# One pre-norm transformer layer on one core: the last group's order on PE, the last half's order on DVE, and Silu in the last feed-forward

## The chip, the core and the metric

The kernel runs on one core of a Trainium2 chip. A core has a matrix engine (PE, whose weight loads the profile lists as PEld), a vector engine (DVE), an activation engine (ACT), a general one (POOL) and a sync engine (SP) that here only issues DMAs. Each engine works through its own instructions in order; they wait for each other through semaphores. The metric is device time in microseconds (us) of one execution; smaller is better. The profile of one execution gives the span from first to last instruction.

## What is computed

Four sequences (B = 4) of T = 512 rows and D = 128 columns, 16 heads of 8, a hidden width of 384:

```python
x = L0_attn_X                                            # (4, 512, 128)
x = x + attention(layernorm(x), W_q, W_k, W_v, W_o)      # rotary q and k, causal softmax, scale 8**-0.5
x = x + ffn(layernorm(x), w_gate, w_up, w_down)

def ffn(x, w_gate, w_up, w_down):                        # int weights times 1/127
    gate = einsum('bsd,hd->bsh', x, wg); up = einsum('bsd,hd->bsh', x, wu)
    return einsum('bsh,dh->bsd', silu(gate) * up, wd)
```

## The kernel before

The four sequences go through one software pipeline. Attention works in 16 units: four heads (a group, g = 0 to 3) of one sequence. For a unit, PE first computes scores with queries on the partitions (`nat_step`, L208 and L213), DVE reduces them to row maxima (L514), and the maxima become rows of q by way of POOL, PE, ACT and a DMA. Then PE computes the same scores the other way round, keys on the partitions (`st_step`, L226): ten steps `i` per unit, which go in turn into two PSUM banks `st0` and `st1`. Steps 0 to 3 are one matmul of 512 columns, 4 to 7 are 384 + 128, and 8 and 9 are 256 + 256. ACT takes the exp of each step out of its bank (`exp_step`, L794), after which the bank is free for step i + 2. POOL sets the causal zeros (`causal`, L955) in three jobs of one, two and two operations, which wait for the fourth, eighth and tenth exp. PE then multiplies with the values in blocks of 128 keys, `kb` (`pv_step`, L240; the weights are 128x32, one of four heads to each quarter of the columns). A value product waits for its mask.

The order on each engine is written out by hand. A unit has `POS` = 11 places `p`; a score step of the unit sits at each place from `ST_AT` = 7 on, and goes on in the places of the next unit. At place 8 (`PV_AT`) stand the value products of the unit before.

The last unit (sequence 3, g = 3) has no successor. So that its end is short, the work of the last sequence from group 2's values on is split into two halves of 256 query rows. `pv_half(g, half, kb)` (L256) does one piece of a value product: half 0 goes to bank `o`, half 1 to bank `nat0`. At place 8 of the last unit all six pieces of group 2 stand together, behind score steps 0 and 1 (the loop starts at score step 0 in place 7). Score steps 2 to 9 and group 3's value products follow. Then, for each half: DVE turns the result back to rows (`turn`, L584), divides by the softmax sum, turns it to columns (`turn_back`, L601), PE multiplies with W_o (L479; between the halves stand eight matmuls without use, L419), and DVE adds x and takes statistics (`add_half`, L737 and L521), aggregates them (`measure`, L531), POOL makes the inverse root `rstd2` (L980, L982), DVE centres (`centre_half`, L537), and PE transposes (L472). ACT copies the transpose to SBUF (L798).

The feed-forward of a half has NC = 3 chunks of 128 hidden rows. For each, PE computes gate and up (L494) into one bank, ACT a Tanh of half the gate (L923), and DVE silu(gate) * up in two operations: (tanh + 1) * gate (L776), and half of that times up (L779). PE's down products (L501) follow for half 0 after all gates and ups, then for half 1; DVE adds x2 (L784) and SP stores each half (L1150). The order of this part on DVE is:

```python
            turn_back(late, n + 1)
            add_half(1)
            centre_half(0)
            measure(1)
            centre_half(1)
```

Of the kernel before, what the change touches and what calls it, by code (L numbers as in the profile page):

```python
# [5 lines left out]
B, T, D = 4, 512, 128  # L6
H, DH = 16, 8
P = 128
# [22 lines left out]
NN, NS = len(NAT), len(STS)  # L31
# [9 lines left out]
NAT_SEQ = [k % NAT_BANKS for k in range(G * NN)]  # L41
ST_SEQ = [i % ST_BANKS for _ in range(G) for i in range(NS)]
PLACE = {(a, kb): (n, c) for n, pieces in enumerate(STS) for a, kb, c in pieces}
WARM = [14, 8, 12, 0]
POS = 11
HB, HT = NB // 2, T // 2
SQ = T // 32
# [7 lines left out]
ST_AT = 7  # L55
PV_AT = 8
PV_ORDER = (0, 1, 3, 2)
MAX_AT = 2


def turned_at(p):

    if p >= ST_AT:
        return 0, p - ST_AT
    return (1, p + POS - ST_AT) if p + POS - ST_AT < NS else None
# [22 lines left out]
def layer_kernel(nc, X_d, w_proj_d, w_ffn_d, ident_d, const_d, out_d):  # L88
    F32, BF16, I32 = mybir.dt.float32, mybir.dt.bfloat16, mybir.dt.int32
    ALU, ACT, AX = mybir.AluOpType, mybir.ActivationFunctionType, mybir.AxisListType  # L90
# [7 lines left out]
    with ctx:  # L98
        def sb(name, shape, dt=F32):
            return ctx.enter_context(nc.sbuf_tensor(name, shape, dt))  # L100

        def sem(name):
            return ctx.enter_context(nc.semaphore(name))

        def bank(name):
            return ctx.enter_context(nc.psum_tensor(name, [P, T], F32))
# [9 lines left out]
        minus, zeros = sb("minus", [P, T], BF16), sb("zeros", [P, T], BF16)  # L116
# [6 lines left out]
        rot = sb("rot", [P, 4, T])  # L123
# [17 lines left out]
        x2, xn2, xn2T = sb("x2", [P, NB, D]), sb("xn2", [P, NB, D]), sb("xn2T", [P, T])  # L141
        th, gated = sb("th", [P, T]), sb("gated", [P, T])
        hT = sb("hT", [P, NC, T])

        nat_b = [bank(f"nat{n}") for n in range(NAT_BANKS)]
        st_b = [bank(f"st{n}") for n in range(ST_BANKS)]
# [4 lines left out]
        gu_b = [(m_b[1], m_b[0], nat_b[0]), (nat_b[1], st_b[0], st_b[1])]  # L151
# [27 lines left out]
        gated_done, h_done, y_done = sem("gated_done"), sem("h_done"), sem("y_done")  # L179
        dve_in = sem("dve_in")  # L180

        act_in, pick_set = sem("act_in"), sem("pick_set")
        exp_done, mtc_done, xtc_done, vc_done = sem("exp_done"), sem("mtc_done"), sem("xtc_done"), sem("vc_done")
        x2tc_done, tanh_done = sem("x2tc_done"), sem("tanh_done")
# [13 lines left out]
        def _(pe):  # L198
# [48 lines left out]
            def pv_half(g, half, kb):  # L247

                pe.wait_ge(mask_done, (B * G - G + g) * MASKS + {0: 1, 1: 2, 3: 3, 2: 5}[kb])
                if g == 2 and kb == 0:  # L250
                    pe.wait_ge(ot_done, 2 * L + 1)
                lo, hi = max(P * kb, HT * half), HT * half + HT
                for a in range(UH):
                    n, c = PLACE[a, kb]
                    c += lo - P * kb
                    mm = pe.matmul((o_b, late_b)[half][32 * a:32 * a + 32, lo:hi], v_aug[:, kb, UH * g + a, :],  # L256
                                   pT[:, g % 2, n, c:c + hi - lo], start=(g == 2 and kb == 0),
                                   stop=(g == 3 and kb == (1, 2)[half]), skip_group_check=True)
                if kb == 2 and g == 2 or g == 3 and kb == (1, 2)[half]:
                    mm.then_inc(pv_done, 1)  # L260
# [24 lines left out]
            def values(b):  # L285

                if b:
                    pe.wait_ge(vc_done, b)
                for i in range(NB):
                    mm = pe.matmul(m_b[0][:, P * i:P * i + P], xnT[:, b, P * i:P * i + P], w_proj[:, 4, :],  # L290
                                   start=True, stop=True)
                mm.then_inc(v_done, 1)
# [27 lines left out]
            def body(b, first, last):  # L320
                for g in range(G):
                    u = b * G + g
                    for p in range(POS):
# [11 lines left out]
                        if first and g == 3 and p == 0:  # L335
                            pe.wait_ge(const_done, 3)
                        if p == MAX_AT:

# [53 lines left out]
                        if g >= 2 and first:  # L392
                            if p == PE_AT["xn_T"]:
                                xn_T(g)
                            if p == PE_AT["v"]:
                                pe.wait_ge(mtc_done, u + 1)
                                pe.wait_ge(xtc_done, g + 1)
                                values(g)
                        if turned_at(p):
                            back_, i = turned_at(p)  # L400
                            if not back_:
                                st_step(u, b, g, i)
                            elif not (first and g == 0):
                                st_step(u - 1, b, (g - 1) % G, i)
                        if p == PV_AT and last and g == 3:
                            for kb in PV_ORDER:
                                for half in range(2):
                                    if P * kb < HT * (half + 1):
                                        pv_half(2, half, kb)
                        elif p == PV_AT and not (first and g == 0):  # L410
                            if first and g == 1:
                                keep_warm(3, o_b)
                            for kb in PV_ORDER:
                                pv_step(u - 1, (g - 1) % G, kb, b - 1 if g == 0 else b, first if g else False)

            def keep_warm(n, out):

                for i in range(WARM[n]):
                    pe.matmul(out[:, :], minus[:, 0:P], minus[:, :], start=True, stop=True)  # L419
# [40 lines left out]
            body(B - 1, False, True)  # L460


            for i in range(POS - ST_AT, NS):
                st_step(B * G - 1, L, G - 1, i)
            for half in range(2):
                for kb in PV_ORDER:
                    if P * kb < HT * (half + 1):
# [39 lines left out]
        def _(dve):  # L507
# [90 lines left out]
            def turn_back(k, n):  # L598

                dve.wait_ge(onat_done, n)  # L600
                dve.transpose(oT[:, 32 * k.start:32 * k.stop],  # L601
                              o_nat[:, k, :, :, :].rearrange("p k t s e -> p (k t s e)")).then_inc(oT_done, 1)
# [122 lines left out]
            def half_of(t, half):  # L725
                return t[:, HT * half:HT * half + HT]

            def blocks(half):
                return slice(HB * half, HB * half + HB)

            early, late = slice(0, SQ // 2), slice(SQ // 2, SQ)
            n = 2 * L + 2
            def add_half(half):

                k = HB * half
                dve.wait_ge(wo_done, L + half + 1)
                dve.tensor_tensor(x2[:, blocks(half), :].rearrange("p i d -> p (i d)"), wo_b[half][:, 0:HT],  # L737
                                  x_sb[:, NB * L + k:NB * L + k + HB, :].rearrange("p i d -> p (i d)"),
                                  ALU.add).then_inc(x2_done, 1)
                dve.wait_ge(x2_done, L + half + 1)  # L740
                spread(lambda i: x2[:, k + i, :], lambda i: stats2[:, k + i, :], ln2, HB)
# [5 lines left out]
            def centre_half(half):  # L747
                k = HB * half
                dve.wait_ge(rs2_done, 2 * (L + half) + 2)
                centre(lambda i: xn2[:, k + i, :], lambda i: x2[:, k + i, :], lambda i: mean_var2[:, k + i, :],  # L750
                       lambda i: rstd2[:, k + i:k + i + 1], xn2_done, HB)
# [12 lines left out]
            invert(1, late, n + 1)  # L764
            divide(1, late, n + 1)
            turn_back(late, n + 1)
            add_half(1)
            centre_half(0)
            measure(1)
            centre_half(1)  # L770
            for half in range(2):
                for c in range(NC):
                    n = NC * (L + half) + c + 1
                    th_h, gu = half_of(rot[:, c, :], half), gu_b[half][c]
                    dve.wait_ge(tanh_done, n)
                    dve.scalar_tensor_tensor(th_h, th_h, 1.0, gu[:, 0:HT], ALU.add,  # L776
                                             ALU.mult).then_inc(gated_done, 1)
                    dve.wait_ge(gated_done, n)
                    dve.scalar_tensor_tensor(half_of(hT[:, c, :], half), th_h, 0.5, gu[:, HT:T], ALU.mult,  # L779
                                             ALU.mult).then_inc(h_done, 1)  # L780
            for half in range(2):
                dve.wait_ge(down_done, L + half + 1)
                y = x2[:, blocks(half), :].rearrange("p i d -> p (i d)")
# [4 lines left out]
        def _(act):  # L788
# [7 lines left out]
            def copy_out(dst, src, wait, n, done):  # L796
                act.wait_ge(wait, n)
                act.activation(dst, src, ACT.Copy).then_inc(done, 1)  # L798
# [78 lines left out]
            for t, both in enumerate(terms):  # L877
                for w in range(2):
                    to = pick[:, w, both[w], :, :].rearrange("p a (s c) -> p a s c", s=2)
                    last = act.activation(to[:, :, :, DH * t:DH * t + DH], heads_i, ACT.Copy)  # L880
# [32 lines left out]
            def half_of(t, half):  # L913
                return t[:, HT * half:HT * half + HT]

            copy_out(half_of(xn2T, 0), x2t_b[0][:, 0:HT], x2t_done, L + 1, x2tc_done)
            for half in range(2):
                for c in range(NC):
                    if half == 0 and c == NC - 1:
                        copy_out(half_of(xn2T, 1), x2t_b[1][:, 0:HT], x2t_done, L + 2, x2tc_done)  # L920
                    n = NC * (L + half) + c + 1
                    act.wait_ge(gu_done, 2 * n)
                    act.activation(half_of(rot[:, c, :], half), gu_b[half][c][:, 0:HT], ACT.Tanh,  # L923
                                   scale=0.5).then_inc(tanh_done, 1)


        @block.gpsimd
# [265 lines left out]
```

## Time and profile before

| what | us |
|---|---|
| device time, median of 3 runs | 230.22 (230.12 to 230.25) |
| the profiled execution's own time | 228.72 |
| its span | 227.0 |
| busy: PE / DVE / ACT / POOL | 199.6 / 166.7 / 126.1 / 115.1 |

The granted TensorE clock is 1.0 over the whole span. The span is cut off at the first and last instruction, so it is shorter than the execution. A row of a timeline gives the start and the length in us; the length runs to the end of the last of the operations that are put together, and operations of one engine can overlap. What stands in square brackets is how long the engine was idle before, and on whom it waited. PE's ends are modelled, its starts are recorded.

### The profile page before, as it was taken

The numbers are of one execution on the slowest core, as the hardware profiler recorded it, in microseconds if no ns is written. First come the engines' busy times: TensorE is split into PE (matmuls) and PEld (weight loads), VectorE is DVE, ScalarE is ACT, GpSimd is POOL, SyncE is SP. The second block draws the span as 40 slices with busy tenths as digits, with TensorE's granted clock in tenths as the row PEclk, the third lists the DMA queues.
The fourth block names the chain that finished last, engine by engine and source line by source line (L and its number), as shares of the span: only waits on it lengthen the run. The fifth ranks groups of instructions, "written<-read, shape, count | busy, mean of one in ns | idle before, by whom it ended". The sixth has DMA issues, their size and how long they took to land.

```text
span 227.0 us, 4271 instructions
## 1 busy us (share of the span) xinstructions
PE 199.6 (88%) x1566; PEld 109.6 (48%) x1566; DVE 166.7 (73%) x360; ACT 126.1 (56%) x250; POOL 115.1 (51%) x213
## 2 busy tenths in 40 slices
PE   6666877777999989999999899999998999998595
PEld 2232533344556445544854455447444554554284
DVE  2358999784395988978789889687769887523673
ACT  8437229384284785854546848455548383755030
POOL 7765357888552978722329787223234341334200
PEclk9999999999999999999999999999999999999999
DMA  6904760308411123092042131821330000010001
GB/s 160 316 7 125 188 109 0 141 6 218 66 50 27 38 39 141 32 221 34 20 103 56 20 142 51 205 32 31 93 74 4 3 2 3 2 46 3 0 0 46
DMA packets 16789, 16.19 MB, mean 71 GB/s; under 512 B 1889, under 2 KB 15425, under 8 KB 16769
## 3 DMA queue, kind: packets, MB, share of 16 engines
q1 hardware_dynamic: 16769, 15.93, 27.7%
q8 instruction: 12, 0.20, 0.4%
q14 instruction: 8, 0.07, 0.1%
HBM read 8.59 MB, written 6.95 MB: 68 GB/s over the span
## 4 chain that ended last, share of the span: by engine, by line
PE 47%; DVE 23%; DMA 10%; POOL 7%; ACT 6%; issue 3%; SPq 1%; POOLq 0%; DVEq 0%; ACTq 0%
PE o L240 11%; DVE m_row L514 11%; PE st L226 7%; PE nat L213 6%; DMA kx<-k_scr 5%; PE nat L208 4%; PE misc L315 4%; ACT pT L794 4%; PE misc L307 3%; PE misc L282 3%; DMA k_scr<-parts 3%; ACT parts L817 2%; DVE stats L521 2%; PE misc L297 1%; DVE rot L576 1%
## 5 line engine op out<-in xcount | busy, mean ns | idle before, releaser
L514 DVE TENSOR_REDUCE m_row<-nat 128x1 f32<-128x512 f32 (+3 forms) x176 | 103.6, 633 | 24.0 <-PE nat L213 23.6
L794 ACT ACTIVATE pT<-st 128x512 f32<-128x512 f32 x160 | 90.0, 594 | 50.4 <-PE st L226 50.1
L226 PE MATMUL st<-qx,kx 128*128 128x512 bf16 (+3 forms) x256 | 60.8, 301 | 4.0 <-ACT pT L794 3.2
L213 PE MATMUL nat<-kx,qx 128*128 128x512 bf16 (+3 forms) x256 | 62.7, 299 | 0.0
L955 POOL TENSOR_SCALAR_AFFINE_SELECT pT<-pT 128x512 f32<-128x512 f32 (+1 forms) x80 | 41.5, 544 | 26.8 <-ACT pT L794 26.8
L208 PE MATMUL nat<-mask,ident 128*128 128x128 bf16 (+2 forms) x176 | 43.1, 245 | 5.3 <-DVE m_row L514 3.5
L226 PEld LDWEIGHTS st<-qx,kx 128*128 128x128 bf16 x256 | 21.3, 97 | 25.9 <-ACT pT L794 15.0
L240 PE MATMUL o<-pT,v_aug 128*32 128x512 f32 (+3 forms) x448 | 33.1, 436 | 0.0
L208 PEld LDWEIGHTS nat<-mask,ident 128*128 128x128 bf16 x176 | 17.1, 97 | 25.8 <-DVE m_row L514 10.2
L213 PEld LDWEIGHTS nat<-kx,qx 128*128 128x128 bf16 x256 | 23.7, 98 | 9.3 <-issue 1.7
L941 POOL CAST m_pad<-m_row 128x16 bf16<-128x16 f32 x16 | 3.8, 237 | 45.5 <-DVE m_row L514 45.5
L240 PEld LDWEIGHTS o<-pT,v_aug 128*32 128x32 f32 x448 | 12.5, 109 | 19.2 <-issue 16.5
L307 PE MATMUL misc<-xn2T,w_ffn 128*128 128x512 f32 x36 | 18.8, 605 | 0.0
L817 ACT ACTIVATE parts<-rest 128x512 bf16<-128x512 f32 x16 | 9.9, 627 | 15.5 <-POOL rest L969 7.2
L584 DVE STREAM_TRANSPOSE o_tok<-o 128x512 f32<-128x512 f32 (+1 forms) x8 | 5.4, 678 | 9.5 <-PE o L256 6.2
L419 PE MATMUL nat<-minus 128*128 128x512 bf16 x34 | 9.7, 444 | 1.9 <-POOL minus L1013 1.9
L282 PE MATMUL misc<-xnT,w_proj 128*128 128x512 f32 x20 | 10.1, 601 | 0.8 <-ACT xnT L798 0.8
L315 PE MATMUL misc<-w_ffn,hT 128*128 128x128 f32 x72 | 10.3, 279 | 0.1
L576 DVE TENSOR_TENSOR rot<-misc,const 128x512 f32<-128x512 f32 x10 | 6.9, 687 | 3.8 <-PE misc L282 3.7
L315 PEld LDWEIGHTS misc<-w_ffn,hT 128*128 128x128 f32 x72 | 9.3, 191 | 0.8 <-DVE hT L633 0.4
L991 POOL TENSOR_SCALAR xn<-x_sb,mean_var,rstd 128x128 f32<-128x128 f32 x12 | 9.4, 795 | 0.1
L838 ACT ACTIVATE th<-misc 128x512 f32<-128x512 f32 x9 | 5.4, 595 | 7.0 <-PE misc L307 7.0
(107 smaller groups left out, 221.0 us busy)
## 6 DMA issues: line engine op xcount, KB each, us to landing
qx<-q_scr SPq DMA_DIRECT2D x9, 192.0 KB
kx<-k_scr SPq DMA_DIRECT2D x9, 192.0 KB
q_scr<-parts SPq DMA_DIRECT2D x3, 384.0 KB, 2.4
k_scr<-parts SPq DMA_DIRECT2D x3, 384.0 KB, 2.6
qx<-q_scr SPq DMA_DIRECT2D x3, 384.0 KB
kx<-k_scr SPq DMA_DIRECT2D x3, 384.0 KB
x_sb<-in_x SPq DMA_DIRECT2D x1, 768.0 KB, 7.7
q_scr<-parts SPq DMA_DIRECT2D x3, 256.0 KB, 2.6
```

The lines of the kernel that those rows point to most:

```text
L208: pe.matmul(o3[:, :, P * j:w], ident16[:, :], mask16[:, :].unsqueeze(1).broadcast_to([P, n, P]) if n > 1 else mask16[:, :].unsqueeze(1), s ...
L213: mm = pe.matmul(o3[:, a, :], qx[:, h, P * j:P * j + P], kx[:, h, 0:w], start=False, stop=True, skip_group_check=True)
L226: mm = pe.matmul(st_b[ST_SEQ[g * NS + i]][:, c:c + T - P * kb], kx[:, h, P * kb:P * kb + P], qx[:, h, P * kb:T], start=True, stop=True)
L240: mm = pe.matmul(o_b[32 * a:32 * a + 32, P * kb:T], v_aug[:, kb, UH * g + a, :], pT[:, g % 2, n, c:c + T - P * kb], start=(g % 2 == 0 and ...
L282: pe.matmul(m_b[(LATER_BANK if b else PROJ_BANK)[n]][:, :], w_proj[:, n, :], xnT[:, b, :], start=True, stop=True).then_inc(proj_done, 1)
L307: pe.matmul(m_b[n][:, :], w_ffn[:, n, P * c:P * c + P], xn2T[:, :], start=True, stop=True).then_inc(gu_done, 1)
L315: mm = pe.matmul(m_b[1][:, P * i:P * i + P], hT[:, c, P * i:P * i + P], w_ffn[:, 2, P * c:P * c + P], start=(c == 0), stop=(c == NC - 1))
L419: pe.matmul(out[:, :], minus[:, 0:P], minus[:, :], start=True, stop=True)
L514: dve.reduce_max(m_row[:, g % 2, NB * a0 + j:NB * (a0 + n - 1) + j + 1:NB], nat_b[NAT_SEQ[g * NN + i]][:, 0:n * w].rearrange("p (a k) -> p ...
L794: act.activation(pT[:, g % 2, i, 0:w], st_b[ST_SEQ[g * NS + i]][:, 0:w], ACT.Exp, scale=SCALE).then_inc(exp_done, 1)
L817: act.activation(parts[:, w, n, :], rest[:, w, :], ACT.Copy).then_inc(done, 1)
L955: pool.affine_select(out=v, in_=v, compare_op=ALU.is_ge, fill=0.0, base=0, pattern=[[0, hi - lo], [1, P]], channel_multiplier=-1).then_inc ...
```

## The change

There are three edits, all behind the start of the last unit's value products.

One: in the last unit the six pieces of group 2's value products no longer stand together. A table gives them an order, first both pieces of half 0, and ahead of each stands one score step, 1 to 6. Steps 7 to 9 follow. Two: DVE's `centre_half(0)` stands ahead of `add_half(1)`. Three: in the last feed-forward ACT computes Silu of the gate, and DVE one product with up per chunk. A Silu of one column stands ahead of ACT's copy of the first transpose. `WARM` gets a fifth entry that nothing uses.

```diff
+LAST_PV = ((0, 0), (0, 1), (1, 0), (1, 1), (1, 3), (1, 2))
...
+                        if last and g == 3 and p > PV_AT:
+                            continue
+                        if turned_at(p) and not (last and g == 3 and p == PV_AT):
...
                         if p == PV_AT and last and g == 3:
-                            for kb in PV_ORDER:
-                                for half in range(2):
-                                    if P * kb < HT * (half + 1):
-                                        pv_half(2, half, kb)
+                            for n, (half, kb) in enumerate(LAST_PV):
+                                st_step(u, b, g, PV_AT - ST_AT + n)
+                                pv_half(2, half, kb)
...
-            for i in range(POS - ST_AT, NS):
+            for i in range(PV_AT - ST_AT + len(LAST_PV), NS):
                 st_step(B * G - 1, L, G - 1, i)
...
             turn_back(late, n + 1)
+            centre_half(0)
             add_half(1)
-            centre_half(0)
             measure(1)
...
-                    dve.scalar_tensor_tensor(th_h, th_h, 1.0, gu[:, 0:HT], ALU.add,
-                                             ALU.mult).then_inc(gated_done, 1)
-                    dve.wait_ge(gated_done, n)
-                    dve.scalar_tensor_tensor(half_of(hT[:, c, :], half), th_h, 0.5, gu[:, HT:T], ALU.mult,
-                                             ALU.mult).then_inc(h_done, 1)
+                    dve.tensor_tensor(half_of(hT[:, c, :], half), th_h, gu[:, HT:T], ALU.mult).then_inc(h_done, 1)
...
+            act.wait_ge(act_in, 1)
+            act.activation(silu_first[:, :], zeros[:, 0:1], ACT.Silu)
             copy_out(half_of(xn2T, 0), x2t_b[0][:, 0:HT], x2t_done, L + 1, x2tc_done)
...
-                    act.activation(half_of(rot[:, c, :], half), gu_b[half][c][:, 0:HT], ACT.Tanh,
-                                   scale=0.5).then_inc(tanh_done, 1)
+                    act.activation(half_of(rot[:, c, :], half), gu_b[half][c][:, 0:HT],
+                                   ACT.Silu).then_inc(tanh_done, 1)
```

On PE, at the last unit's value products (`st0`, `st1` are the score banks, `o` and `nat0` the banks of the two halves), stood before:

```order
L226 MATMUL st0<-qx,kx 128x512
L226 MATMUL st1<-qx,kx 128x512
L256 MATMUL o<-pT,v_aug 32x256 x4
L256 MATMUL nat0<-pT,v_aug 32x256 x4
L256 MATMUL o<-pT,v_aug 32x128 x4
L256 MATMUL nat0<-pT,v_aug 32x256 x4
L256 MATMUL nat0<-pT,v_aug 32x128 x4
L256 MATMUL nat0<-pT,v_aug 32x256 x4
L226 MATMUL st0<-qx,kx 128x512
```

and now (the lines are three further down in the file):

```order
L229 MATMUL st0<-qx,kx 128x512
L229 MATMUL st1<-qx,kx 128x512
L259 MATMUL o<-pT,v_aug 32x256 x4
L229 MATMUL st0<-qx,kx 128x512
L259 MATMUL o<-pT,v_aug 32x128 x4
L229 MATMUL st1<-qx,kx 128x512
L259 MATMUL nat0<-pT,v_aug 32x256 x4
L229 MATMUL st0<-qx,kx 128x384
L229 MATMUL st0<-qx,kx 128x128
L259 MATMUL nat0<-pT,v_aug 32x256 x4
L229 MATMUL st1<-qx,kx 128x384
L229 MATMUL st1<-qx,kx 128x128
```

Score steps 2 to 6 moved in between the pieces; step 6 and the last piece stand behind these rows in the same way.

On DVE, behind the division of the second half, stood before:

```order
L601 STREAM_TRANSPOSE oT<-o_nat 128x256
L737 TENSOR_TENSOR x<-st,x_sb 128x256
L521 BN_STATS stats<-x 128x6 x2
L537 TENSOR_SCALAR xn<-x,mean_var,rstd 128x128 x2
L531 BN_AGGR mean_var<-stats 128x2 x2
L537 TENSOR_SCALAR xn<-x,mean_var,rstd 128x128 x2
L776 SCALAR_TENSOR_TENSOR rot<-rot,misc 128x256
L779 SCALAR_TENSOR_TENSOR hT<-rot,misc 128x256
```

and now:

```order
L606 STREAM_TRANSPOSE oT<-o_nat 128x256
L542 TENSOR_SCALAR xn<-x,mean_var,rstd 128x128 x2
L742 TENSOR_TENSOR x<-st,x_sb 128x256
L526 BN_STATS stats<-x 128x6 x2
L536 BN_AGGR mean_var<-stats 128x2 x2
L542 TENSOR_SCALAR xn<-x,mean_var,rstd 128x128 x2
L781 TENSOR_TENSOR hT<-rot,misc 128x256 x2
```

The first half's two centrings moved ahead of the second half's sum and statistics, and each chunk has one operation.

On ACT, the end of the program is now:

```order
L795 ACTIVATE pT<-st 128x512 x14
L919 ACT_TABLE_LOAD
L919 ACTIVATE silu_first<-zeros 128x1
L799 ACTIVATE xn2T<-nat 128x256
L927 ACTIVATE rot<-misc 128x256 x2
L799 ACTIVATE xn2T<-o 128x256
L927 ACTIVATE rot<-nat 128x256 x2
```

The second and third of these rows are new; the table load is the only one behind the one at the start of the program.

## Rows read from the trace of the kernel before

**Rows 1.** The page, part 4: the chain's shares by engine.

```profile
PE 47%; DVE 23%; DMA 10%; POOL 7%; ACT 6%; issue 3%; SPq 1%; POOLq 0%; DVEq 0%; ACTq 0%
```

**Rows 2.** Timeline, PE: start, length, line, tiles, shape, count; last unit's values.

```profile
200.22 0.38 PE L226 MATMUL st<-qx,kx 128*128 128x512 bf16 x1
200.52 0.64 PE L256 MATMUL o<-pT,v_aug 128*32 128x256 f32 x8
...
200.98 0.61 PE L256 MATMUL nat<-pT,v_aug 128*32 128x256 f32 x8
201.41 0.40 PE L256 MATMUL o<-pT,v_aug 128*32 128x128 f32 x8
...
202.50 0.40 PE L256 MATMUL nat<-pT,v_aug 128*32 128x256 f32 x4
...
202.83 0.60 PE L226 MATMUL st<-qx,kx 128*128 128x512 bf16 x2
...
203.91 0.39 PE L226 MATMUL st<-qx,kx 128*128 128x384 bf16 x2 [0.47 <-ACT pT L794]
```

**Rows 3.** Timeline, ACT, POOL and DVE over the last unit's exps.

```profile
200.41 1.09 ACT L794 ACTIVATE pT<-st 128x512 f32<-128x512 f32 x2 [0.29 <-PE st L226]
203.25 4.33 ACT L794 ACTIVATE pT<-st 128x512 f32<-128x512 f32 x8 [1.75 <-PE st L226]
...
205.91 0.59 ACT L794 ACTIVATE pT<-st 128x512 f32<-128x512 f32 x1
...
206.57 0.63 POOL L955 TENSOR_SCALAR_AFFINE_SELECT pT<-pT 128x512 f32<-128x512 f32 x1 [1.53 <-ACT pT L794]
...
207.81 0.45 DVE L584 STREAM_TRANSPOSE o_tok<-o 128x256 f32<-128x256 f32 x1 [6.20 <-PE o L256]
```

**Rows 4.** Timeline, PE, from the output product of half 1 on.

```profile
212.45 0.71 PE L479 MATMUL st<-w_proj,oT 128*128 128x128 f32 x4 [0.61 <-DVE oT L601]
214.71 0.44 PE L472 MATMUL nat<-ident,xn 128*128 128x128 f32 x2 [1.54 <-DVE xn L537]
215.62 1.99 PE L494 MATMUL misc<-xn2T,w_ffn 128*128 128x256 f32 x8 [0.47 <-ACT xn2T L798]
217.45 0.38 PE L472 MATMUL o<-ident,xn 128*128 128x128 f32 x2
...
221.12 1.50 PE L501 MATMUL nat<-w_ffn,hT 128*128 128x128 f32 x12
222.67 1.60 PE L501 MATMUL o<-w_ffn,hT 128*128 128x128 f32 x12
```

**Rows 5.** Timeline, DVE and POOL, from the first half's statistics on.

```profile
210.61 0.49 DVE L521 BATCH_NORM_STATS2 stats<-x 128x6 f32<-128x128 f32 x2
211.21 0.25 DVE L531 BATCH_NORM_AGGREGATE mean_var<-stats 128x2 f32<-128x6 f32 x2
...
211.85 0.73 POOL L982 TENSOR_TENSOR rstd<-rstd,power 128x2 f32<-128x2 f32 x1
...
213.66 0.49 DVE L521 BATCH_NORM_STATS2 stats<-x 128x6 f32<-128x128 f32 x2
214.06 0.59 DVE L537 TENSOR_SCALAR xn<-x,mean_var,rstd 128x128 f32<-128x128 f32 x2
214.56 0.24 DVE L531 BATCH_NORM_AGGREGATE mean_var<-stats 128x2 f32<-128x6 f32 x2
215.95 0.60 DVE L537 TENSOR_SCALAR xn<-x,mean_var,rstd 128x128 f32<-128x128 f32 x2 [1.14 <-POOL rstd L982]
...
222.19 0.42 DVE L779 SCALAR_TENSOR_TENSOR hT<-rot,st 128x256 f32<-128x256 f32 x1
```

**Rows 6.** Timeline, ACT: the table load at the start, and the last feed-forward.

```profile
0.78 1.28 ACT L871 ACT_TABLE_LOAD   x1 [0.78 <-PEq L1186]
...
215.18 0.38 ACT L798 ACTIVATE xn2T<-nat 128x256 f32<-128x256 f32 x1 [7.59 <-PE nat L472]
...
221.32 0.38 ACT L923 ACTIVATE rot<-st 128x256 f32<-128x256 f32 x1 [0.48 <-PE st L494]
```

More of the change, by code:

```diff
@@ L43 @@
 PLACE = {(a, kb): (n, c) for n, pieces in enumerate(STS) for a, kb, c in pieces}
-WARM = [14, 8, 12, 0]
+WARM = [14, 8, 12, 0, 2]
 POS = 11
@@ L143, in layer_kernel @@
         hT = sb("hT", [P, NC, T])
+        silu_first = sb("silu_first", [P, 1])
         nat_b = [bank(f"nat{n}") for n in range(NAT_BANKS)]
@@ L398, in body @@
                                 values(g)
-                        if turned_at(p):
+                        if last and g == 3 and p > PV_AT:
+                            continue
+                        if turned_at(p) and not (last and g == 3 and p == PV_AT):
                             back_, i = turned_at(p)
```

## The prediction

> **What bounds the kernel now.** I read the page's chain first, and of it only the end: all three edits lie in the last 27 us, and the instruction order of everything before 200 us is the same. The whole chain is 47% PE and 23% DVE [rows 1]; no engine bounds this end alone, so I followed it in order of time. It has three stretches.
>
> Stretch one, 200.0 to 207.8 us. PE puts scores 0 and 1 of the last group into the two score banks, then does all value products of group 2 for 2.3 us, and only at 202.83 gives score 2 [rows 2]. ACT has done its two exps by then and stands idle for 1.75 us; then come eight exps in 4.33 us [rows 3]. POOL starts the mask on exp 7 (the eighth) at 206.57, and the first half's value products, kb 1 among them, wait for it; DVE turns their result at 207.81 [rows 3]. So the start of exp 7, 205.91, sets all that follows. The eight are not held by ACT: two exps in a row start 0.49 apart, but the two banks go round in 1.08 us (score 2 at 202.83, score 4 in the same bank at 203.91), 0.54 per score [rows 2, 3].
>
> Stretch two, 207.8 to 215.6: a single chain through DVE. DVE has the first half's centring queued behind the second half's sum and statistics. Its rstd is ready at 212.58 (211.85 + 0.73), its centring starts at 214.06, and PE stands idle 1.54 us before it can transpose at 214.71 [rows 4, 5].
>
> Stretch three, 215.6 to the end. PE does gates and ups back to back: first of them at 215.62, the second half's transpose at 217.45, first down half at 221.12, and at 222.67 the last down half. DVE does two operations of 0.42 per chunk; the last ends at 222.61 [rows 4, 5]. The twelve down products of half one take 1.50, of which the last's 0.28 could overlap by 0.17 with a next one, as they do among themselves, so PE's slot is free at 221.12 + 1.50 - 0.17 = 222.45; it waits 0.21 for DVE.
>
> **Edit 1, value products in six pieces.** Work stays the same; what is added is changes of PE between 128x128 and 128x32 weights. Before, there is one change in and one out. In, score 1 at 200.22 to the first value product at 200.52: 0.31 (unrounded), where 0.22 is a 512-column score's own time (a pair takes 0.60 where one takes 0.38), so 0.09 more. Out: the last four products start at 202.50, the score at 202.83: 0.33 instead of 0.22, so 0.11 more [rows 2]. A 256-column piece takes 0.46 from a change (200.52 to 200.98), a 128-column piece half of the 0.43 of one without a change (200.98 to 201.41), plus 0.02 for the start: 0.24. Scores of 384+128 columns count 0.23 (their two starts are 0.17 apart, and the second has 128 columns).
>
> From one score to the next across a piece of 256: 0.22 + 0.09 + 0.46 + 0.11 = 0.88 (0.89 after the split scores); across a piece of 128: 0.66 (0.68). Score 1 starts at 200.22. Score 2: 201.10; it needs exp 0 out of its bank, 200.41 + 0.60 = 201.01 plus 0.06, so PE sets it by 0.03. Score 3: 201.76. Score 4: 202.64. Score 5: 203.53. Score 6: 204.21. Score 7: 205.10; from score 3 on the exps are well out of the banks. Exp 7 starts 0.43 after its score (202.83 to 203.25): 205.53, against 205.91. Score 8 and 9 follow at 205.34 and 206.19 (exp 7 ends 206.13, plus 0.06), 0.37 before their times. **Gain 0.37 us** of an idle time of 1.75. The rest goes to ten more changes (1.0 us), and to the interleave making PE the bound, 4.9 us for six scores and pieces, where ACT would need 3.2. POOL's masks, the value products of group 3 and DVE's turn all follow exp 7 and shift with it. The pieces wait for masks of group 2; the first stands where it stood and no other earlier by more than 0.02, so these waits pass as before.
>
> Bounds: if changes were free between two banks, exp 7 could come at exp 1 plus three rounds, 200.91 + 3 x 1.08 = 204.15, gain 1.75. If each of the twelve waited for the modelled end of the product before (0.38 instead of 0.31 and 0.33), 6 x 0.07 + 6 x 0.05 = 0.7 more, a loss of 0.35. I take the rows, since they show the very pair of instructions.
>
> The Trainium skill's "TensorEngine Tiling (Array Packing)", section "Tiling Modes", says that changing the tiling mode drains TensorE. The rows agree that a change costs something, but the next weights start before the modelled end of the last products (202.50 + 0.40 = 202.90, score at 202.83), so a full drain is not what they show; by the page's rule taken in full the first edit would be the loss of 0.35 above.
>
> **Edit 2, first half centred first.** Times here are those of before, so 0.37 has to come off each. The first half's two centrings now stand right behind the second half's turning back, for which PE waits until 212.45. They wait for rstd: 212.62 to 213.22 (0.60 for the two). The second half's sum behind them can't start before PE's output products end at 213.16 (212.45 + 0.71), so it is late by 0.02 at most [rows 4, 5]. PE can transpose at 213.22 + 0.06 = 213.28 instead of 214.71, 1.43 earlier. ACT's copy follows (idle by then), and gates start at 214.19. PE works through two chunks (215.62 to 217.45, 1.83) until 216.02, and then wants the transpose of half two. That one's chain: statistics end at 213.66 + 0.49 = 214.15, aggregation follows 0.10 behind as it did for half one (210.61 + 0.49 to 211.21), at 214.25 instead of 214.56, so all of it 0.31 earlier, and its centring, before 215.95 to 216.55, ends at 216.24 [rows 5]. So PE transposes at 216.30, not 216.02: a new wait of 0.28, which eats part of the 1.43. The stall becomes the second half's rstd. From 217.45 to 216.30 is 1.15; starting after a wait costs the pair 0.06 (0.44 against 0.38) [rows 4]. **Gain 1.09 us** at the first down half: 220.03.
>
> **Edit 3, Silu.** It removes six DVE operations of 0.42. PE's six chunks take 0.86 each and DVE's two operations 0.43 each, so both run at one pace; without Silu DVE would start its twelve after the second centring, 216.25 + 6 x 0.86 = 221.4, and PE's slot for the last half would be free at 222.45 - 1.09 = 221.36. With it, the last chunk's gate is ready at 221.32 - 1.09 = 220.23 on ACT (0.38, as Tanh), then 0.42 on DVE: 221.06 with 0.05 between them, 0.3 of slack [rows 6]. PE runs from one down half into the next: it saves the wait of 0.21 and the slow start of a product after a wait (1.60 against 1.50 for twelve) [rows 4]. **Gain 0.31 us**. Added are one table load of 1.28 and a Silu of one column on ACT, behind the last exp (207.58). ACT is idle until 215.18, 7.59 us, and now until 213.75 [rows 6]. Hidden with 4.8 us to spare; if it had no cover it would cost 1.3. Silu itself no row shows: from below it is the Copy of as many columns, also 0.38; from above it has 0.3 of slack at the end and 0.86 of pitch before it costs anything. Between those I take 0.38 since the Tanh it replaces is the same form of instruction; a gain below that has nothing to be gained by.
>
> The Trainium skill, "ScalarE: Activation LUTs", section "What ACT_TABLE_LOAD costs", gives 1283 ns for the load and about 1380 ns of drain. The 1.28 agrees with this trace's; by the page's sum 2.66 would still lie inside the idle time, and the time would be the same.
>
> **Sum.** 0.37 + 1.09 + 0.31 = 1.77 us. The profiled span goes from 227.0 to 225.2 and its execution from 228.72 to 226.95. The median of the runs shown is 230.22, 1.5 above the profiled one; the same 1.77 off it gives **228.4 us**.
>
> **Rivals.** (a) PE's changes are cheaper than the rows say when few products are queued (the second gap partly a fill that overlaps with the wait): up to 1.38 more, 227.1. For it: the score loop has slack from score 3 on. Against: the rows have 0.31 and 0.33 with nothing waited for.
> (b) Each change is a full drain, or PE's waits between pieces add to each: edit 1 gives -0.35, sum 1.05, 229.2. For it: after a wait a PE product starts slower, and the new order has a wait before each score. Against: the rows.
> (c) Only the tail pays or only part of the sum, because something not seen (the second half's root, the transposes) is late: with edit 2 at the 0.31 by which the second half's chain moves, 0.37 + 0.31 + 0.31 = 1.0, again 229.2.
> (d) Slower: ACT's Copy and Silu don't share a table, and ACT reloads between them. The stretch has copy, two Silus, copy, four Silus: three more loads of 1.28, all on the way from transpose to down product, 3.8 less 0.3 of slack, so 1.77 turns into -1.8: 232.0. It decides from two loads on. Against it: the instruction order shows a single further load, ahead of all of them.
> (e) The edit doesn't do what it says: were centring still late behind the sum, PE's idle 1.54 would stay. The order of DVE rules that out; it is in (c).
>
> **Chances.** Forecast (within 0.5 of 228.4) 0.80, (a) 0.07, (b) and (c) together 0.09, (d) 0.02, other 0.02. The range 227.7 to 229.2 leaves out most of (a), and (d). About 0.2% is what a measurement of this kernel can tell from no change, here 0.46 us: faster by more 0.94, within it 0.03, slower by more 0.03.
>
> **What the profile after should show.** ACT's idle time before the third exp of the last group falls from 1.75 to near 0, but exps 2 to 7 stand about 0.66 to 0.89 apart with idle time before each, waiting for PE. Score to score across a piece is 0.88 or 0.66. DVE's first turn is at 207.44. PE's idle time before the first transpose falls from 1.54 to 0.1, and a new one of about 0.28 on DVE stands before the second. The last two down halves follow each other with no wait; one table load stands between the last exp and the copy. I am wrong in edit 1 if scores are under 0.7 or over 1.0 apart across 256 columns, in edit 2 if PE transposes half two later than 0.9 us ahead of before (0.37 taken off), in edit 3 if a Silu takes over 0.7 or a second load stands on ACT.

## The result

| | us |
|---|---|
| changed kernel, median of 4 runs | 226.9 (226.71 to 227.18) |
| kernel before, median of 4 runs | 230.17 (228.4 to 230.25) |
| ratio | 0.988, 95% interval 0.983 to 0.993 |
| span of the profiled execution, changed / before | 225.3 / 227.0 |

The change gains 3.3 us where 1.77 were forecast, and 226.9 lies below the range of 227.7 to 229.2. The two profiled spans differ by 1.7, as forecast. So the page compared with the page fits and the time doesn't; the next parts are about what lies between.

The profile after, PE's timeline over the last unit's values, which answers to [rows 2]. Columns are start, length, line, tiles, shape, count:

```profile
200.28 0.38 PE L229 MATMUL st<-qx,kx 128*128 128x512 bf16 x1
200.59 0.64 PE L259 MATMUL o<-pT,v_aug 128*32 128x256 f32 x8
201.16 0.39 PE L229 MATMUL st<-qx,kx 128*128 128x512 bf16 x1
201.48 0.43 PE L259 MATMUL o<-pT,v_aug 128*32 128x128 f32 x8
201.84 0.39 PE L229 MATMUL st<-qx,kx 128*128 128x512 bf16 x1
202.16 0.64 PE L259 MATMUL nat<-pT,v_aug 128*32 128x256 f32 x8
202.73 0.39 PE L229 MATMUL st<-qx,kx 128*128 128x384 bf16 x2
```

Scores stand 0.88 (200.28 to 201.16), 0.68 and 0.89 apart, forecast 0.88, 0.66 and 0.88. ACT in the same stretch, with the table load, and for [rows 3] and [rows 6]:

```profile
200.48 2.38 ACT L795 ACTIVATE pT<-st 128x512 f32<-128x512 f32 x4 [0.29 <-PE st L229]
203.16 0.60 ACT L795 ACTIVATE pT<-st 128x512 f32<-128x512 f32 x1 [0.30 <-PE st L229]
204.05 1.28 ACT L795 ACTIVATE pT<-st 128x512 f32<-128x512 f32 x2 [0.30 <-PE st L229]
205.62 1.68 ACT L795 ACTIVATE pT<-st 128x512 f32<-128x512 f32 x3 [0.30 <-PE st L229]
207.32 1.28 ACT L919 ACT_TABLE_LOAD   x1
208.61 0.20 ACT L919 ACTIVATE silu_first<-zeros 128x1 f32<-128x1 bf16 x1
213.46 0.38 ACT L799 ACTIVATE xn2T<-nat 128x256 f32<-128x256 f32 x1 [4.64 <-PE nat L477]
215.06 0.38 ACT L927 ACTIVATE rot<-misc 128x256 f32<-128x256 f32 x1 [1.22 <-PE misc L499]
```

The idle 1.75 is gone and exp 7 comes at 205.62, but ACT now waits for PE before nearly every exp. The one table load lies in idle time with 4.64 us left behind it, and a Silu takes 0.38, as a Tanh did.

PE's timeline from the second output product on, which answers to [rows 4]:

```profile
212.16 0.71 PE L484 MATMUL st<-w_proj,oT 128*128 128x128 f32 x4 [0.60 <-DVE oT L606]
212.98 0.44 PE L477 MATMUL nat<-ident,xn 128*128 128x128 f32 x2
213.89 1.99 PE L499 MATMUL misc<-xn2T,w_ffn 128*128 128x256 f32 x8 [0.47 <-ACT xn2T L799]
216.00 0.44 PE L477 MATMUL o<-ident,xn 128*128 128x128 f32 x2
216.28 1.89 PE L499 MATMUL nat<-xn2T,w_ffn 128*128 128x256 f32 x8
...
219.73 1.50 PE L506 MATMUL nat<-w_ffn,hT 128*128 128x128 f32 x12
221.07 1.50 PE L506 MATMUL o<-w_ffn,hT 128*128 128x128 f32 x12
```

The first transpose has no idle time ahead of it any more (1.54 before). The second starts 3.02 behind it, where 2.74 were enough in [rows 4]: that is the new wait of 0.28. The two down halves follow each other 1.34 apart, where it was 1.55.

The stage table of all traces, each number the difference of two starts (exp 0 and exp 7: ACT; turn: DVE's turn of half 0 in [rows 3]; T0, T1: PE's transposes; D0, D1: PE's down halves; end: DVE's last sum). The profiled execution of "before" is the one shown ahead of the prediction; "c_before" and "a_after" are the two programs run again.

| kernel | exp 0 to 7 | 7 to turn | turn to T0 | T0 to T1 | T1 to D0 | D0 to D1 | D1 to end |
|---|---|---|---|---|---|---|---|
| before | 5.49 | 1.90 | 6.90 | 2.74 | 3.67 | 1.55 | 1.64 |
| changed | 5.15 | 1.90 | 5.46 | 3.02 | 3.73 | 1.34 | 1.54 |
| c_before | 5.50 | 1.89 | 6.89 | **4.35** | 3.67 | 1.55 | 1.64 |
| e1_pieces | 5.15 | 1.90 | 6.89 | **4.70** | **4.77** | 1.55 | 1.64 |
| e2_centre | 5.50 | 1.89 | 5.46 | 3.02 | 3.73 | 1.55 | 1.64 |
| e3_silu | 5.50 | 1.89 | 6.89 | **4.71** | **4.75** | 1.34 | 1.54 |
| e4_no_silu | 5.14 | 1.90 | 5.46 | 3.02 | 3.73 | 1.55 | 1.64 |
| e5_no_pieces | 5.50 | 1.90 | 5.46 | 3.03 | 3.73 | 1.34 | 1.54 |
| e6_no_centre | 5.15 | 1.90 | 6.89 | **4.22** | 3.67 | 1.34 | 1.54 |
| e7_pairs | 4.47 | 1.92 | 5.47 | 3.02 | 3.73 | 1.34 | 1.54 |
| e8_bursts | 4.72 | 1.90 | 5.47 | 3.03 | 3.73 | 1.34 | 1.54 |
| w1_gap_filled | 5.50 | 1.90 | 6.89 | 2.74 | 3.67 | 1.55 | 1.64 |
| w2_unwarmed | 5.14 | 1.90 | **5.65** | **4.68** | **4.02** | 1.34 | 1.54 |
| a_after | 5.15 | 1.90 | 5.47 | 3.03 | 3.73 | 1.34 | 1.54 |

Bold is what the order of the program doesn't explain. The experiments come in the order in which they settle it.

### The profile page after: what moved, and what is told of

Read it like the earlier page. It is cut to its first block, busy times and chain, and to the rows that moved or that the text cites. A ratio compares the mean times of both kernels' runs of the same rounds, so it can differ in the third digit from the quotient of the medians.

```text
span 225.3 us, 4244 instructions
## 1 busy us (share of the span) xinstructions
PE 198.9 (88%) x1543; PEld 109.4 (49%) x1566; DVE 164.4 (73%) x354; ACT 128.0 (57%) x252; POOL 115.1 (51%) x213
## 4 chain that ended last, share of the span: by engine, by line
PE 51%; DVE 19%; POOL 13%; DMA 5%; ACT 5%; issue 3%; another core or an unknown queue 1%; SPq 1%; POOLq 0%; DVEq 0%; ACTq 0%
DVE m_row L519 10%; PE o L243 10%; PE st L229 6%; PE nat L216 6%; PE misc L310 5%; PE nat L211 4%; PE misc L318 4%; PE nat L424 4%; DMA kx<-k_scr 3%; PE misc L285 3%; POOL pT L959 2%; ACT pT L795 2%; ACT parts L818 2%; POOL rest L973 2%; DVE rot L581 1%
## 5 line engine op out<-in xcount | busy, mean ns | idle before, releaser
L216 PE MATMUL nat<-kx,qx 128*128 128x384 bf16 (+3 forms) x251 | 60.9, 297 | 0.0
L229 PE MATMUL st<-qx,kx 128*128 128x128 bf16 (+3 forms) x239 | 54.5, 295 | 3.5 <-ACT pT L795 2.8
L424 PE MATMUL nat<-minus 128*128 128x512 bf16 x33 | 10.3, 475 | 1.9 <-POOL minus L1017 1.9
```

What stands on the lines that cost most here:

```text
L216: mm = pe.matmul(o3[:, a, :], qx[:, h, P * j:P * j + P], kx[:, h, 0:w], start=False, stop=True, skip_group_check=True)
L229: mm = pe.matmul(st_b[ST_SEQ[g * NS + i]][:, c:c + T - P * kb], kx[:, h, P * kb:P * kb + P], qx[:, h, P * kb:T], start=True, stop=True)
```

## The kernel before again, and each edit alone

**c_before** is the kernel before without any edit.

> The kernel before itself, run as if it were a changed one, to see the two levels of its time (228.4 to 228.7 and 230.1 to 230.25). Theory A, the higher level comes from something upstream of the change and falls on any kernel by chance: the runs here show both levels, a span of 227.0 at the lower and 228.5 at the higher, ratio near 1.000. Theory B, 230.2 is the level of this kernel and 228.7 a rare one: nearly all runs at 230.2. In either case the last 27 us are those of before, so the added 1.5 us lie ahead of 200 us.

Twelve runs, median 230.84 (230.09 to 231.82), none at the 228.7 of the page. The windows of its trace say why. The same four stretches first of the execution shown ahead of the prediction, then of this one (stretch, its length, PE busy and count, granted clock as a share of full, DMA):

```profile
205.00:213.00 8.00, 6.84 (x72) 1.00 0.01 2
213.00:216.00 3.00, 0.98 (x6) 1.00 0.00 0
216.00:220.00 4.00, 4.00 (x21) 1.00 0.00 0
220.00:224.00 4.00, 3.95 (x30) 1.00 0.00 0
```

```profile
205.00:213.00 8.00, 6.64 (x69) 1.00 0.01 2
213.00:216.00 3.00, 1.15 (x6) 1.00 0.00 0
216.00:220.00 4.00, 3.79 (x11) 0.57 0.00 0
220.00:224.00 4.00, 4.00 (x24) 1.00 0.00 0
```

From 216 to 220 the granted clock is 0.57 on the mean, so for most of it at the lower of its two levels, 1.2 instead of 2.4 GHz, and PE issues 11 matmuls where it issued 21. Ahead of it PE was busy for 1.15 of 3 us (0.98 in the execution without a fall). T0 to T1 takes 4.35 instead of 2.74. The expectation that the added time lies ahead of 200 us is wrong for most of it: of the 2.2 us by which the span is longer, 1.61 lie between T0 and T1, in the clock. The other 0.6 lie ahead of exp 0. There the same trace has a second stretch at the lower clock, which the execution shown ahead of the prediction doesn't have:

```profile
20.00:26.00 6.00, 4.51 (x22) 0.72 0.76 190
```

Since exp 0 also moves by as much between traces without such an early fall, what it cost isn't shown.

The mean granted clock of each run sorts all 79 runs of the kernel before that were made for the experiments, c_before's twelve among them:

| mean granted clock | runs | median us | least and most |
|---|---|---|---|
| 1.0 | 10 | 228.53 | 228.41 to 229.14 |
| 0.993 | 34 | 230.23 | 229.74 to 230.83 |
| 0.985 | 35 | 231.69 | 230.53 to 232.36 |

Of the two theories B is nearer: the time of the page is the rare one, though the others lie at two levels and not at one. By the medians, what is missing from 1 fits the time lost: 0.007 x 228.5 = 1.6 against 1.7 measured, 0.015 x 228.5 = 3.4 against 3.2. The Trainium skill's "TensorE: Matmul & The Clock Gate", section "HAM oscillation — how this bites in real kernels", counts a throttled stretch as half its length lost, which is the same sum. The medians agree with it, single runs need not: the mean doesn't say where the clock fell. The profiled run of c_before is at 0.985 by two falls, one early, and is 2.4 above 228.5 instead of 3.4; that of e3_silu below is at 0.985 by one fall of twice the length in the last stage, which costs 3.05 by the stage table.

**e1_pieces** is the first edit alone (the diff of the first edit ahead of the prediction).

> Only the six value pieces between the scores. By the sum of the prediction 0.37 us less span at equal timing upstream; by the rival of cheap changes up to 1.75 less, by the rival of a full drain for each change 0.35 more. On the trace: score to score 0.88 across 256 columns, 0.66 across 128. If the edit also moved the level of the runs (theory B'), the median would be 1.5 us or more below before.

By the trace, exp 0 to 7 is 5.15 against 5.50: 0.35 less, with the scores 0.88 and 0.68 apart (199.91, 200.79, 201.47 on PE). All 12 runs: 1 at clock 1.0 (228.25), 7 at 0.993 (median 229.86), 4 at 0.985 (230.71). At 0.993 that is 0.37 less than the kernel before. The median of all, 229.95, is 0.57 less than the 230.52 of the runs beside it, a mixture of the edit and of how often the clock fell. It doesn't move the kernel off the lower levels.

**e3_silu** is the third edit alone.

> Only Silu. PE runs from one down half into the next: 0.21 of wait and 0.10 of slow start go, 0.31 less. If the table load isn't hidden, 1.0 more; if ACT reloads between Copy and Silu, over 2 us more. If Silu takes as long as Tanh its row reads 0.38.

Its median is 231.34, against 230.52 of before beside it: read like that, Silu costs 0.8 us. But 7 of its 12 runs are at 0.985 and 5 at 0.993, none at 1.0. At 0.993 its median is 229.80 against 230.23, at 0.985 231.51 against 231.69: 0.2 to 0.4 less. D0 to D1 falls from 1.55 to 1.34 and D1 to the end from 1.64 to 1.54, the forecast 0.31 in both its parts. The windows of its trace:

```profile
205.00:213.00 8.00, 6.80 (x71) 1.00 0.01 2
213.00:216.00 3.00, 0.98 (x4) 0.78 0.00 0
216.00:220.00 4.00, 4.00 (x11) 0.50 0.00 0
220.00:224.00 4.00, 4.00 (x16) 0.81 0.00 0
```

By these means the clock is down from about 214.7 to 221.5 us; the eight products behind the first transpose take 3.78 us for 1.99:

```profile
214.62 0.67 PE L473 MATMUL nat<-ident,xn 128*128 128x128 f32 x2 [1.54 <-DVE xn L538]
215.76 3.78 PE L495 MATMUL misc<-xn2T,w_ffn 128*128 128x256 f32 x8 [0.47 <-ACT xn2T L795]
```

**e2_centre** is the second edit alone.

> Only the first half's centring ahead of the second half's sum. DVE then bounds the feed-forward, with twelve operations behind the second centring: last one ends about 1.1 to 1.2 us earlier than in before (221.5 against 222.61), so 1.1 less. By the rival in which only the second half's chain moves, 0.31 less.

```profile
212.66 0.71 PE L479 MATMUL st<-w_proj,oT 128*128 128x128 f32 x4 [0.60 <-DVE oT L601]
213.49 0.44 PE L472 MATMUL nat<-ident,xn 128*128 128x128 f32 x2
...
221.79 1.60 PE L501 MATMUL o<-w_ffn,hT 128*128 128x128 f32 x12
```

The transposes start right behind the output products. From turn to end its trace has 15.40 us, the profiled execution of before 16.50: 1.10 less, as forecast. But the median is 227.72 against 230.52, 2.8 less, ratio 0.990 (0.987 to 0.993). No run is at 0.993 or 0.985: 8 of 12 at 0.999 or above (median of the seven at 1.0 227.61) and 4 at 0.992 (227.94). In the profiled one, which is at 0.992, that clock is lost at 20 to 26 us (granted 0.72 there), and from 205 to 225 it is 1.0. So this edit alone keeps the clock up in the last stage, by this trace and by the times of the runs but one: of the three others at 0.992, which have no trace, one took 228.99. The early fall costs little: the four runs at 0.992 have a median 0.3 above the seven at 1.0, and the fastest of them, 227.48, lies among those. From 20 to 26 us DVE is busy for 5.58 of 6.00 us in that trace and PE for 4.57. A fall of the same size at 216 cost 1.61 in c_before.

## Each edit undone

**e4_no_silu**, **e5_no_pieces** and **e6_no_centre** are the changed kernel with one edit taken back each.

> The changed kernel with Tanh and two DVE operations per chunk again. Theory (Silu's worth stays 0.31 with the others in): PE waits for DVE by 0.1 to 0.2 before the last down half, 0.2 to 0.3 us more than the changed kernel, 1.4 to 1.5 less than before at equal timing upstream. Rival (with the first half earlier, DVE has room and Silu is worth nothing): equal to the changed kernel.

The median is 227.1, all six runs at clock 1.0. Turn to end is 15.40 against 15.10 of the changed kernel: in the traces Silu is worth 0.30 with the others in as well. The medians don't resolve it: 227.1 here, 226.9 and 227.16 (a_after, below) for the changed kernel. Its last DVE product starts at 220.22 and PE's last down half at 220.70, as [rows 4, 5] have it for the kernel before.

> The changed kernel with the value products in one block again. At equal timing upstream 0.35 more than the changed kernel, 1.4 less than before. If the pieces were what keeps the changed kernel off the higher level, its runs would show both levels.

The median is 227.53, all six at 0.992 or above; exp 0 to 7 is 5.50 against 5.15. The pieces don't keep the clock up, they gain their 0.35; the medians differ by 0.6 and 0.4 from those two of the changed kernel.

> The changed kernel with the first half's centring behind the second half's sum again. At equal timing upstream 1.09 more than the changed kernel, 0.65 to 0.7 less than before (0.37 + 0.31).

The median is 229.68, with 4 runs at 1.0 (228.26), 6 at 0.993 (229.76) and 2 at 0.985. The lower levels are back. In its trace T0 to T1 is 4.22, and turn to T0 is 6.89 again, 1.43 more than changed. Against all runs of before at the same clock it is 0.3 (at 1.0) to 0.5 us (at 0.993) faster, against those beside it (228.5 and 229.97) 0.2 at both, where I had expected 0.65 to 0.7. The first and third edit are worth 0.35 and 0.31, together 0.66, by the stage table; the times show less, and why stays open. Since starts of the last unit differ by up to 1.2 us between traces (exp 0 at 199.90 to 201.13), a few tenths between medians of four and of ten runs say little.

## What makes the clock fall

Two experiments change nothing but idle time of PE. **w1_gap_filled** is the kernel before with six matmuls without use in the idle stretch:

```diff
-WARM = [14, 8, 12, 0]
+WARM = [14, 8, 12, 0, 6]
...
-                if half == 0:
-                    keep_warm(1, down_b[0])
+                keep_warm((1, 4)[half], down_b[0])
```

> The kernel before with six more matmuls without use (512 columns, 1.3 us) behind the output products of half 1, where PE stands idle for 1.54 us; nothing else is changed, and the transpose behind them stays where it was. Theory (the idle stretch of PE at 213 us lets the granted clock fall to half in most runs of the kernel before): no run below 1.0 behind 205 us, median at the kernel before's upper-clock level, 228.5 to 228.9, so 1.5 less than before. Rival (the fall comes with the load of the whole kernel or by chance, and the second edit acts by its order alone): levels and median as before, 230.2 to 230.8.

```profile
212.01 0.71 PE L479 MATMUL st<-w_proj,oT 128*128 128x128 f32 x4 [0.60 <-DVE oT L600]
212.56 1.46 PE L419 MATMUL nat<-minus 128*128 128x512 bf16 x6
214.26 0.44 PE L472 MATMUL nat<-ident,xn 128*128 128x128 f32 x2 [0.25 <-DVE xn L536]
215.17 1.99 PE L493 MATMUL misc<-xn2T,w_ffn 128*128 128x256 f32 x8 [0.47 <-ACT xn2T L797]
```

Turn to T0 stays 6.89, and the chain is that of before in every stage. The clock stays up behind the filled stretch:

```profile
213.00:216.00 3.00, 2.28 (x11) 1.00 0.00 0
216.00:220.00 4.00, 4.00 (x21) 1.00 0.00 0
```

The median is 228.77 against 230.55 of the 15 runs of before beside it, none of which was at 1.0 (9 at 0.993, 6 at 0.985). Six of the seven runs are at 228.27 to 228.90, one of these at a mean clock of 0.992. So 1.8 of the 3.3 us can be had without any of the three edits, by matmuls whose result nobody reads. The seventh run is 230.44 at 0.993. So the expectation that no run falls didn't hold for it. It has no trace, and where its clock fell stays open; the filled kernel still has idle times of 0.60, 0.25 and 0.47 there.

**w2_unwarmed** goes the other way: the changed kernel without its eight matmuls without use between the output products.

```diff
-WARM = [14, 8, 12, 0, 2]
+WARM = [14, 0, 12, 0, 2]
```

> The changed kernel without the eight matmuls without use between the two halves' output products (1.8 us more of idle PE at 209.9 to 211.7, nothing on the chain is removed or added). Theory of the idle stretch: the clock falls in some runs or all, behind 210 us, and these are 1.5 to 4 us longer than 226.9. Rival: 226.9 and clock 1.0.

```profile
209.34 0.71 PE L484 MATMUL st<-w_proj,oT 128*128 128x128 f32 x4 [0.15 <-DVE oT L606]
212.38 1.23 PE L484 MATMUL st<-w_proj,oT 128*128 128x128 f32 x4 [2.33 <-DVE oT L606]
213.40 0.63 PE L477 MATMUL nat<-ident,xn 128*128 128x128 f32 x2
214.51 3.78 PE L499 MATMUL misc<-xn2T,w_ffn 128*128 128x256 f32 x8 [0.47 <-ACT xn2T L799]
```

```profile
205.00:213.00 8.00, 5.05 (x69) 0.93 0.01 2
213.00:216.00 3.00, 2.52 (x9) 0.50 0.00 0
216.00:220.00 4.00, 4.00 (x15) 0.65 0.00 0
220.00:224.00 4.00, 4.00 (x29) 1.00 0.00 0
```

PE stands idle for 2.33 us, and from about 212 us the clock is at half; the output products themselves take 1.23 for 0.71. Of nine runs one stays at 0.999 (227.18), two are at 0.992 (228.4 and 228.47), six at 0.985 or 0.978 (229.16 to 230.53); median 229.2. The changed kernel beside it, **a_after**, had none:

> The changed kernel once more, beside the others of this set. Theory (the clock): its granted clock stays 1.0 behind 205 us in every run, and its median is within 0.3 of 226.9, whatever levels the kernel before shows beside it.

Six runs, 226.82 to 227.44, all at 1.0; median 227.16 against 230.55, ratio 0.985 (0.982 to 0.987). Filling PE's idle time takes the falls away from the one kernel in six of seven runs, where none of the 15 runs beside it was at 1.0. Emptying it makes eight of nine runs of the other at least 1.2 us longer than 227.16. The order of work on the chain is the same in both pairs, so the idle stretch is shown to bring the falls on. What decides between one execution and the next, and whether it is the single idle time or the small amount of work around it as a whole, these runs don't tell.

## Where the pieces stand

The changed kernel has twelve changes between the two shapes of weights. Two more kernels give the same pieces in other places. **e7_pairs** is the faster version that the stage table pointed to:

```diff
-LAST_PV = ((0, 0), (0, 1), (1, 0), (1, 1), (1, 3), (1, 2))
+LAST_SEQ = (1, (0, 0), (0, 1), 2, 3, (1, 0), (1, 1), 4, 5, (1, 3), 6, 7, (1, 2), 8)
...
-                            for n, (half, kb) in enumerate(LAST_PV):
-                                st_step(u, b, g, PV_AT - ST_AT + n)
-                                pv_half(2, half, kb)
+                            for step in LAST_SEQ:
+                                if isinstance(step, int):
+                                    st_step(u, b, g, step)
+                                else:
+                                    pv_half(2, *step)
...
-            for i in range(PV_AT - ST_AT + len(LAST_PV), NS):
+            for i in range(9, NS):
```

> The changed kernel with the same six pieces in other places: score 1, pieces (0,0) (0,1), scores 2 3, pieces (1,0) (1,1), scores 4 5, piece (1,3), scores 6 7, piece (1,2), score 8. Four bursts, so eight changes of the weights' shape instead of twelve, and both banks given at once. If the changes of PE cost 0.09 and 0.11 as the rows say, exp 7 starts at 204.9 (of before's clock of events) instead of 205.55, and the kernel is 0.6 to 0.7 faster than the changed one. If the gain of the pieces was limited by something else (the banks, ACT), equal to the changed kernel within 0.2.

```profile
200.54 0.86 PE L259 MATMUL o<-pT,v_aug 128*32 128x256 f32 x16
201.33 0.63 PE L229 MATMUL st<-qx,kx 128*128 128x512 bf16 x2
201.89 1.07 PE L259 MATMUL nat<-pT,v_aug 128*32 128x256 f32 x16
202.90 0.61 PE L229 MATMUL st<-qx,kx 128*128 128x384 bf16 x4
203.44 0.42 PE L259 MATMUL nat<-pT,v_aug 128*32 128x128 f32 x8
203.98 0.88 PE L229 MATMUL st<-qx,kx 128*128 128x384 bf16 x4
```

Exp 0 to 7 takes 4.47: 1.02 of the idle 1.75 are gained instead of 0.35. The median is 226.31 (226.1 to 226.43), ratio to before 0.983 (0.979 to 0.987), the lowest of this study. The trace has exp 7 0.68 earlier than in the changed kernel, as expected. Nothing between exp 7 and the end changed.

**e8_bursts** has (1,3) and (1,2) together ahead of scores 6 and 7:

```diff
-LAST_SEQ = (1, (0, 0), (0, 1), 2, 3, (1, 0), (1, 1), 4, 5, (1, 3), 6, 7, (1, 2), 8)
+LAST_SEQ = (1, (0, 0), (0, 1), 2, 3, (1, 0), (1, 1), 4, 5, (1, 3), (1, 2), 6, 7, 8)
```

> The six pieces in three bursts: two, two, and (1,3) with (1,2) together, ahead of scores 6 and 7. Six changes of the weights' shape instead of the eight of the kernel with four bursts and the twelve of the changed one. The third burst stands ahead of score 6: scores 2 and 3 as in the kernel with four bursts, then score 6 at 203.42 + 0.09 + 0.68 + 0.11 = 204.2 instead of 203.98. Exp 7 at 205.1, 0.4 earlier than in the changed kernel and 0.2 later than with four bursts: median 226.5 where four gave 226.3. If only the number of changes counts, it is faster than four bursts by 0.2 or more.

Exp 0 to 7 takes 4.72, 0.25 more than with four bursts (expected 0.2), and the median is 226.59 against 227.16 of the changed kernel in the same set. Fewer changes alone aren't it: with six changes exp 7 comes later than with eight, because the last piece now stands ahead of score 7 and not behind it.

## Why the prediction was wrong

Right, term by term, against the stage table:

- Edit 1: forecast 0.37, measured 0.34 (5.49 to 5.15). The 0.88 and 0.66 per score held. Rivals (a) and (b), cheap changes and full drains, would have given 1.75 and -0.35. A change of tiling mode, for which the Trainium skill's "TensorEngine Tiling (Array Packing)", section "Tiling Modes", states a drain of TensorE, costs no more here than the rows of before said.
- Edit 2: turn to D0 went from 13.31 (6.90 + 2.74 + 3.67) to 12.21, 1.10 where 1.09 was forecast, with the 1.43 and the new wait of 0.28 in it.
- Edit 3: 0.21 + 0.10, as forecast; one table load, hidden. Rival (d) is out.
- The changed profile's span is 225.3, forecast 225.2.

Wrong is the step "the median of the runs shown is 230.22, 1.5 above the profiled one; the same 1.77 off it gives 228.4". It took the 1.5 us as something constant that lies outside the profile and outlives the change. It was a granted clock of 1.2 GHz for part of the last 15 us in most executions, and the profiled one was of the minority with 1.0 throughout. (The three runs of 230.12 to 230.25 have no clock on record; their times are those of the 34 runs at 0.993.) What brought it on was PE's idle 1.54 us at 213.2, which stands in [rows 4] and which the prediction counted on removing. Edit 2 was costed by the order of DVE's work alone, 1.09, and its second effect, 1.7 us or more in 69 of 79 runs, left out: 1.77 + 1.5 is the 3.3 measured. The signs were there: a profiled execution 0.65% below runs that agree to 0.06% among themselves, and a kernel that has 8 matmuls without use a few us ahead of that idle time. The right account was 228.72 - 1.77 = 226.95 for a kernel whose clock stays up, and the range should have held both bases.

The range was also short on its own terms: it had no rival in which the clock takes part, neither for a gain nor for a loss.

## What to carry to other kernels

When the profiled execution is faster or slower than the timed runs by more than their spread, find out what differs before subtracting anything, by the mean granted clock of each run first; then compare kernels at one clock. The mean doesn't say where the clock fell, so look for the place in a trace of that level. An idle stretch of PE on the chain can cost more than its own length: behind the 1.54 us here, 1.5 to 3.1 were lost in the products that follow, in the four traces in which the clock fell there. Work moved in between other work costs PE its changes of weights' shape, 0.2 us per pair here, so move it in few bursts, and leave behind the step on the chain what can wait.

## What the runs showed of the hardware

- The mean granted clock was below 1.0 in some executions of one program and not in others: 69 of 79 runs of the kernel before, 0 of 10 of the changed one.
- One mean clock, 0.985, came from two falls far apart in c_before (at 20 to 26 and 216 to 220 us) and from one longer fall in e3_silu (about 214.7 to 221.5 us); the times were 230.91 and 231.37.
- So a fall is not a property of the program alone, and one profile can't rule it out; idle time of PE in the profile can hint at it.
- PE was busy for about a third of the 3 us ahead of the products in the kernel before (0.98 of 3.00 at 213 to 216), and for 2.42 of the same stretch in the changed one, where no fall was seen.
- A fall early in the program, at 20 to 26 us, cost little: runs of e2_centre at 0.992, of which the traced one fell there, have a median of 227.94 against 227.61 at 1.0, with the two groups overlapping.
- A change from 128x128 to 128x32 weights and back cost 0.09 and 0.11 us of PE's time, and the scores stood as far apart as that gives in all six pieces of the changed kernel.
